# Sixteen steps of a gated delta rule reordered: groups of heads outside, chunks inside, unrolled

### What is the reference?

```python
x: (2, 512, 256); H = 16; HKV = 4; DK = DV = 128; HID = 256
qkv = silu(causal_dwconv(x @ qkv_w.T, conv_w))       # 4 taps along the sequence
q, k, v = split(qkv); k, v repeated for the 4 heads of each group
q = l2norm(q) * DK ** -0.5; k = l2norm(k)
alpha = exp(log_sigmoid(x @ gk_w.T) / 16); beta = sigmoid(x @ b_w.T)
def step(S, (q_t, k_t, v_t, a_t, b_t)):              # scan over 512 tokens, S starts at 0
    S = S * a_t
    delta = (v_t - k_t @ S) * b_t
    S = S + outer(k_t, delta)
    return S, q_t @ S
o = o * rsqrt(mean(o * o) + EPS) * out_norm_w * silu(x @ g_w.T)
x = layernorm(x + o @ o_w.T)
x = layernorm(x + (silu(x @ w_gate.T) * (x @ w_up.T)) @ w_down.T)
```

### Which lines change?

The steps now run group by group, with the four chunks of a group inside, fully unrolled. The weights of a group are loaded and split once, in its first step, 4 times in place of 16. The state is kept for one group only. In a first chunk, where the state is zero, its products, the scaling of the state and the part of O from it are left out. The output product of each step is added to the residual tile `x_res` by VectorE; the layernorms of the four chunks follow in the last group's steps. x is split once, whole, and tables are read in place. The last row of `x_T` halo widens a projection from 262 to 264 columns.

```diff
-HALO = TAPS - 1
+HALO = TAPS
         def schedule(eng, emit):
-            for j in range(HKV):
-                emit((0, j), (0, j + 1))
-            with eng.Fori(1, NC - 1) as c:
-                for j in range(HKV):
-                    emit((c, j), (c, j + 1))
-            for j in range(HKV):
-                emit((NC - 1, j), (NC - 1, j + 1) if j + 1 < HKV else None)
+            for step in range(STEPS):
+                emit(step, step + 1 if step < LAST else None)
...
 # TensorE
-                    for b in range(B):
+                    for b in range(B if has_state(chain) else 0):
                         bank = claim(f"KS{b}", chain, build)
-                        mm(bank[:], lhsT=kvT[p][:, 0, b], rhs=state[:, j, b], start=True, stop=True)\
+                        mm(bank[:], lhsT=kvT[p][:, 0, b], rhs=state[:, b], start=True, stop=True)\
                             .then_inc(ks_ready.sem, 1)
...
-                    for b in range(B):
+                    for b in range(B if has_state(chain) else 0):
                         for h in range(GRP):
                             last = mm(bankY[b][:, h * D:(h + 1) * D], lhsT=qT[p][:, h, b],
-                                      rhs=state[:, j, b, h * D:(h + 1) * D], start=True, stop=True)
+                                      rhs=state[:, b, h * D:(h + 1) * D], start=True, stop=True)
...
 # VectorE
+            def add_out(step):
+                c = chunk_of(step)
+                y_ready.wait(dve, step, 1)
+                if ends_rows(step) and c:
+                    dve.wait_ge(ln_done, c)
+                tt(out=lnb[:] if ends_rows(step) else x_res[:, c], in0=bankO[:].rearrange("p (b d) -> p b d", b=B),
+                   in1=x_res[:, c], op=ALU.add).then_inc(y_added.sem, 1)
+                if not ends_rows(step):
+                    return
...
+                if finish and last_step:
+                    add_out(last_step - 1)
...
-                        copy_build(nxt)
+                    if chain is None:
+                        split_x(XW, HALO + S, 2)
...
+                        if not has_state(chain):
+                            ts(R[:, b, 0], v_tok[p][:, b], -1.0, None, ALU.mult).then_inc(r_done.sem, 1)
+                            continue
...
+                            ts(O[:, b], bankH[b][:].rearrange("p (h t) -> p h t", h=GRP), -1.0, None, ALU.mult)\
+                                .then_inc(o_done.sem, 1)
+                            continue
...
+                            ts(state[:, b], bankY[b][:], -1.0, None, ALU.mult).then_inc(s_done.sem, 1)
+                            continue
...
 # GpSimd
-                if run:
-                    wg_hi_done.wait(pool, chain, 1)
+                if run and new_group(chain):
+                    wg_hi_done.wait(pool, group_of(chain), 1)
                     g_ready.wait(pool, last_step, 2)
                     tt(out=wg_lo[:], in0=wg_raw[:], in1=wg_hi[:], op=ALU.subtract).then_inc(wg_lo_done.sem, 1)
...
-                if finish:
-                    wo_hi_done.wait(pool, last_step, 1)
+                if finish and new_group(last_step):
+                    wo_hi_done.wait(pool, group_of(last_step), 1)
...
-                if has_next(build):
-                    w_low((build[0], build[1] + 1))
+                if has_next(build) and new_group(build + 1):
+                    w_low(build + 1)
```

More of the change, by code:

```diff
@@ L85, with __init__, group_of, chunk_of @@
 class Signal:
[L88 to L94, removed]
-    def wait(self, eng, step, k):
-        v = self.value(step, k)
-        if not isinstance(v, int) or v > 0:
-            eng.wait_ge(self.sem, v)
[L103 to L112, removed]
-def has_next(step):
[L117 to L131, removed]
+    def __init__(self, sem, per, given=None):
+        self.sem, self.per, self.given = sem, per, given
+    def wait(self, eng, step, k):
+        if self.given is None:
+            v = step * self.per + k
+        else:
+            v = sum(map(self.given, range(step))) * self.per + (k if step >= 0 and self.given(step) else 0)
+        if v > 0:
+            eng.wait_ge(self.sem, v)
+STEPS = HKV * NC
+LAST = STEPS - 1
+def group_of(step):
+    return step // NC
+def chunk_of(step):
+    return step % NC
+def has_state(step):
+    return chunk_of(step) > 0
+def has_next(step):
+    return step is not None and step < LAST
+def new_group(step):
+    return step is not None and step < STEPS and step % NC == 0
+def ends_rows(step):
+    return LAST - NC < step <= LAST
 def build_program(nc, xT, xtok, wqkvT, wgT, wgbT, convw, onw, owT, wgateT, wupT, wdownT, const, out):
@@ L156, in build_program @@
         beta = sb("beta", NC * TC)
[L158 to L161, removed]
+        x_hi, x_lo = (sb(n, KT, B, HALO + S, dtype=F32R) for n in ("x_hi", "x_lo"))
         qT2 = sb("qT", 2, GRP, B, P)
@@ L215, in build_program @@
             DT = step_sb("DT", B, GRP, P)
-            state = step_sb("state", HKV, B, GRP * D)
+            state = step_sb("state", B, GRP * D)
+            x_T = step_sb("x_T", KT, B, HALO + S)
         with ExitStack() as whole:
@@ L243, in halves, with tcol, trow @@
             return x.rearrange("p h (k t m) -> p (h k) t m", t=2, m=LEVELS[lv])[:, :, which, :]
[L245 to L251, removed]
+        def tcol(t, b, step, h):
+            c0 = (chunk_of(step) * B + b) * H + group_of(step) * GRP + h
+            return tabs[:, t, c0:c0 + 1]
+        def trow(t, b, step):
+            c0 = (chunk_of(step) * B + b) * H + group_of(step) * GRP
+            return tabs[:, t, c0:c0 + GRP]
         ld_x, ld_res, ld_gb, ld_cst, ld_small = (sem(n) for n in ("ld_x", "ld_res", "ld_gb", "ld_cst", "ld_small"))
@@ L257, in build_program @@
         su = {n: sem("su_" + n) for n in (
-            "gb", "z", "abs", "exp", "exp1", "ln", "lg0", "lg", "lgr", "lgh", "lgl", "beta", "cum", "tab", "w", "state", "pw", "one",
+            "gb", "z", "abs", "exp", "exp1", "ln", "lg0", "lg", "lgr", "lgh", "lgl", "beta", "cum", "tab", "w", "pw", "one",
             "strict")}
@@ L381, in emit @@
             def emit(chain, build):
-                if has_next(build):
[L384 to L389, removed]
+                if new_group(build) and group_of(build) + 1 < HKV:
+                    g = group_of(build)
+                    w_lo_done.wait(sp, g, 1)
+                    sp.dma_start(w_raw[:], wqkvT[:, g + 1]).then_inc(ld_w.sem, 16)
+                if new_group(chain) and group_of(chain) + 1 < HKV:
+                    g = group_of(chain)
+                    wg_lo_done.wait(sp, g, 1)
+                    sp.dma_start(wg_raw[:], wgT[:, g + 1]).then_inc(ld_wg.sem, 16)
+                if chain == LAST:
                     proj_ready.wait(sp, LAST, TILES)
-                    w_lo_done.wait(sp, LAST, 1)
+                    w_lo_done.wait(sp, HKV - 1, 1)
                     silu_done.wait(sp, LAST, 3)
@@ L395, in emit @@
                         sp.dma_start(place, w).then_inc(ld, 16)
[L396 to L401, removed]
+                if chain and new_group(chain - 1) and group_of(chain - 1) + 1 < HKV:
+                    g = group_of(chain - 1)
+                    wo_lo_done.wait(sp, g, 1)
+                    sp.dma_start(wo_raw[:], owT[:, (g + 1) * GRP:(g + 2) * GRP]).then_inc(ld_wo.sem, 16)
+            emit(None, 0)
             for b in range(B):
@@ L425, in claim @@
                         k += len(FILL)
-                        was_chain = None if is_step(chain, 0, 0) else before(chain)
+                        was_chain = None if chain == 0 else chain - 1
                         was_build = chain
@@ L431, in claim @@
                         for signal, step, n in consumed(FILL[k], was_chain, was_build):
-                            if step:
+                            if step is not None:
                                 signal.wait(pe, step, n)
@@ L441, in project @@
                 if tile == "k":
[L442 to L445, removed]
+                    pe.wait_ge(x_ready, 1 if build == 0 else 2)
+                    w_hi_done.wait(pe, group_of(build), 1)
+                    w_lo_done.wait(pe, group_of(build), 1)
+                t0 = chunk_of(build) * P
+                parts = [(w[:, k, m * P:(m + 1) * P], x[:, k, :, t0:t0 + XW])
+                         for k in range(KT) for w, x in ((w_hi, x_hi), (w_hi, x_lo), (w_lo, x_hi))]
                 for n, (w, x) in enumerate(parts):
@@ L450, in emit @@
             def emit(chain, build, tail=False):
-                last_step = before(chain) if chain else None
-                finish = last_step is not None and not is_step(last_step, 0, -1) and not is_step(chain, NC, 1)
+                last_step = chain - 1 if chain is not None else None
+                finish = chain is not None and 0 < chain <= STEPS
                 run = chain is not None and not tail
                 if run:
-                    p, j = chain[1] % 2, chain[1] % HKV
-                if build:
```

(128 more changed lines are left out.)

224 lines of the change are left out of this document (104 added, 120 removed).

### What does the profiler show before the change?

How to read it: one execution, slowest core, us unless ns; L and a number is a source line. 1 busy time by engine, 2 the same in 40 slices (tenths; PEclk the granted TensorE clock), 3 DMA queues, 4 the chain that set the end, 5 groups by cost and what they waited for, 6 DMA issues and landing times.

```text
span 874.5 us, 15961 instructions
## 1 busy us (share of the span) xinstructions
PE 725.4 (83%) x4598; PEld 620.5 (71%) x4598; DVE 713.6 (82%) x2115; ACT 519.6 (59%) x1647; POOL 529.9 (61%) x463
## 2 busy tenths in 40 slices
PE   5479879797879899897979797978798988968885
PEld 4467759595858687685768685957586867858885
DVE  3799998989989898989889999889898985645544
ACT  2346757666575857593757576665758575853221
POOL 4455857676576867585557576765868665523322
PEclk9579989898999988998889898989989899979898
DMA  7011010102010011102010101010110013000000
GB/s 245 5 56 37 25 61 25 61 25 61 25 54 32 28 35 30 57 26 64 25 60 26 60 26 60 26 61 25 47 38 26 1 49 145 25 0 7 8 11 25
DMA packets 10296, 37.33 MB, mean 43 GB/s; under 512 B 1376, under 2 KB 3424, under 8 KB 9696
## 3 DMA queue, kind: packets, MB, share of 16 engines
q1 hardware_dynamic: 10208, 36.28, 12.6%
HBM read 35.23 MB, written 1.05 MB: 41 GB/s over the span
## 4 chain that ended last, share of the span: by engine, by line
PE 46%; DVE 28%; issue 16%; POOL 6%; ACT 3%; DMA 1%; DVEq 0%; POOLq 0%; ACTq 0%; SPq 0%
DVE zprod L1063 8%; PE bank L487 6%; PE bank L447 5%; DVE conv L1037 5%; PE bank L622 4%; PE bank L629 4%; PE bank L475 3%; PE bank L468 3%; POOL sub L1399 3%; PE bank L518 3%; DVE zsub L1067 3%; PE bank L576 3%; PE bank L636 3%; PE bank L715 2%; PE bank L585 2%
## 5 line engine op out<-in xcount | busy, mean ns | idle before, releaser
L1063 DVE TENSOR_TENSOR zprod<-sub,zsub 128x20 f32<-128x20 f32 (+15 forms) x512 | 170.5, 372 | 19.1 <-POOL sub L1399 18.1
L1037 DVE SCALAR_TENSOR_TENSOR conv<-bank,w_conv,conv 128x256 f32<-128x256 f32 x288 | 130.1, 479 | 8.0 <-ACT conv L764 3.5
L1422 POOL TENSOR_TENSOR HT<-zsub,cst 128x512 f32<-128x512 f32 x32 | 38.4, 1220 | 147.9 <-DVE zsub L1067 147.9
L487 PEld LDWEIGHTS bank<-HT,W 128*128 128x128 f32 x768 | 93.5, 195 | 10.2 <-issue 7.5
L622 PE MATMUL bank<-wg_hi,xg_hi 128*128 128x512 f32 x64 | 34.7, 542 | 71.8 <-DVE OT_lo L1171 71.8
L487 PE MATMUL bank<-HT,W 128*128 128x64 f32 x768 | 93.2, 275 | 0.1
L764 ACT ACTIVATE conv<-bank,w_conv 128x256 f32<-128x256 f32 x96 | 45.5, 475 | 72.0 <-PE bank L447 71.7
L447 PE MATMUL bank<-xb_hi,w_hi 128*128 128x262 f32 x192 | 66.5, 346 | 18.6 <-POOL w_lo L1449 6.9
L1067 DVE TENSOR_REDUCE zsub<-zprod 128x4 f32<-128x20 f32 (+15 forms) x512 | 77.1, 187 | 0.5 <-DVE zprod L1063 0.5
L909 ACT ACTIVATE gated<-bank 128x512 f32<-128x512 f32 x32 | 21.1, 672 | 89.4 <-PE bank L622 89.4
L622 PEld LDWEIGHTS bank<-wg_hi,xg_hi 128*128 128x128 f32 x64 | 15.1, 236 | 80.1 <-DVE OT_lo L1171 78.0
(11 more groups left out here) (175 smaller groups left out, 2439.9 us busy)
## 6 DMA issues: line engine op xcount, KB each, us to landing
w_raw<-wqkvT SPq DMA_DIRECT2D x16, 768.0 KB, 4.3
wg_raw<-wgT SPq DMA_DIRECT2D x16, 512.0 KB, 3.5
wo_raw<-owT SPq DMA_DIRECT2D x16, 512.0 KB, 3.5
x_T<-xT SPq DMA_DIRECT2D x1, 1030.0 KB, 4.9
x_res<-xtok SPq DMA_DIRECT2D x2, 512.0 KB, 6.3
ff_all<-wgateT SPq DMA_DIRECT2D x1, 1024.0 KB, 5.7
ff_all<-wupT SPq DMA_DIRECT2D x1, 1024.0 KB, 8.8
ff_all<-wdownT SPq DMA_DIRECT2D x1, 1024.0 KB, 10.8
```

The source lines that it names most:

```text
L487: last = mm(bankH[b][:, h * HALF:(h + 1) * HALF], lhsT=W[:, lv, b, h], rhs=halves(HT[:, b, h:h + 1], lv, 1), start=True, stop=True)
L1037: stt(out=conv[:, m], in0=view[:, :, HALO - i:XW - i], scalar=w_conv[:, bj * TILES + m, TAPS - 1 - i:TAPS - i], in1=conv[:, m], op0=ALU.mu ...
L1063: tt(out=zprod[:, b, :, 0:t + 1], in0=sub[:, b, :, t, 0:t + 1], in1=zsub[:, b, :, 0:t + 1], op=ALU.mult).then_inc(z_prod.sem, 1)
```

### How fast was the old version?

| | |
|---|---|
| time, median of 3 | 877.52 us |
| span of the profiled execution | 874.5 us |
| PE, DVE, ACT, POOL busy | 725.4, 713.6, 519.6, 529.9 us |
| chain that ended last: PE, DVE, issue, POOL | 46%, 28%, 16%, 6% |
| 34 to 720 us (the steps): PE busy | 582.6 of 686 us |
| granted clock, 34 to 75 us; 75 to 118 us | 0.75; 1.00 |
| state products on kT (L585), 64 matmuls | 30.3 us |
| R from them on DVE (L1146), 128 operations | 34.6 us |
| DVE sum of a 128x512 PSUM bank with a 128x512 tile (L1200) | 681 ns |
| low parts on POOL: w_lo, wo_lo, wg_lo, 16 each | 55.0, 39.9, 38.3 us |
| OT_lo of four steps in the chain of waits starts at | 306.71, 353.89, 397.71, 447.85 us |

### Faster or slower?

Run time went down by 9.7%.

The changed kernel takes 790.53 us (median of 4 runs, 788.57 to 792.65) against 877.5 us: a ratio of 0.9031, 95% interval 0.8997 to 0.9064, 87 us less. The profiled execution has a span of 789.1 us, 85.4 less than the 874.5 of before.

What follows compares the result with a forecast made beforehand. The prediction took TensorE and VectorE to bound the steps in turns, with TensorE as the floor. Its terms, 55 + 18 + 12 - 8 - 3 + 4 = 78 us saved, gave 799 us, range 776 to 823.

Steps and rivals of the forecast that it cites:

- VectorE held by GpSimd: In the steps, VectorE's 128x8 products stand still during GpSimd's long weight subtractions; about 74 us lost in 16 steps.
- Its size: Keeping GpSimd's weight subtractions in 4 of 16 steps frees about 55 us, nearly all on the path, since TensorE waits.
- lighter weight work and a better clock: Less weight work on ScalarE and GpSimd, and a better kept clock (0.91 before), counted together as 4 us gained.
- State products left out in the first chunks: In four first chunks TensorE drops 15 us of state products and VectorE most of 34.6/4 us in R; together 18 us.
- Copies and loop turns: Copies at the starts of three later chunks and the loop turns go: 4 us each, 12 us in all.
- Twelve sums into the residual: VectorE adds 12 sums of 0.68 us each, counted as 8 us against the gain.
- Layernorms gathered at the end: Layernorms gathered at the end, before the feed-forward, cost about 3 us against the gain.
- The slower side: TensorE, its pauses gone, gets clock 0.75; step work stretches to about 690 us, kernel about 900; chance of slower 0.03.

### Why was the prediction right, and which terms of it were not?

The forecast was 799 us with a range of 776 to 823; it took 790.5. The mechanism was right. That the sum came within 9 us is in part luck: terms that gave nothing and terms that gave more than their length offset each other.

- **VectorE held by GpSimd, the main cause.** The forecast said that VectorE stands still in its substitution (short 128x8 products) while GpSimd subtracts the high part of the weights from them to get the low part, that TensorE waits behind it, and that 12 of 16 steps would be rid of this. That is the measured cause: with nothing changed in the old kernel but GpSimd's three subtractions, cut short in 12 steps, it took 792.7 us (ratio 0.9058, 0.9026 to 0.9089), against 790.5 us for the whole change (0.9031, 0.8997 to 0.9064). With subtractions of two of the old sizes put back at the old places of the changed kernel, on data that nobody needs, it took 854.1 us, 63.5 more; moved to where VectorE works mostly from PSUM they cost 13 us. The Trainium skill, "SBUF — State Buffer", section "SBUF: two separate sides", calls the pair of ports that VectorE and GpSimd share an exclusive lock, held for the whole instruction by whichever starts first, a GpSimd operation or a VectorE operation that has two SBUF inputs (against a GpSimd operation that reads SBUF) or runs in a two-port mode. The traces agree for two inputs: in the changed kernel two such products of 128x8 elements, begun at 311.70 us, were through only at 315.09, as GpSimd's 3.48 us subtraction ended at 314.98. A VectorE operation on two elements of one SBUF tensor was held too, 2.06 us; in which mode it ran no trace shows.
- **Its size was set too low, 55 us.** Cutting the projection and output weights' subtractions alone gave 75 us. The forecast priced the hold by its length. But TensorE had idled behind it, 71.8 us over 14 waits, some 5 us each, and then ran at the lower clock: matmuls of 0.40 us took 0.63. With these two subtractions cut short the same 4598 matmuls took 699.0 us in place of 725.4, at a granted clock of 0.957 in place of 0.908. The wait for VectorE gave back 59.4 us, the clock 26.4, and a wait for another product of VectorE, the values, took 8.3. A further 4 us had been set aside for lighter weight work and a better clock; the gate weights' subtraction alone, cut in addition, took the ratio from 0.9146 to 0.9058, about 8 us.
- **State products left out in the first chunks, 18 us: wrong.** With them put back the changed kernel took 788.6 us (ratio 0.8997, 0.8938 to 0.9057), no slower. Their 3.9 us a step of TensorE time were not on the path: the next 16 matmuls wait for a product that GpSimd makes behind its coefficients, and start at the same place of the step with the state products or without them (13.76 and 13.78 us behind the same earlier matmul). Without them TensorE waits 2.4 us there and then runs these 16 in 3.65 us in place of 2.02, at a granted clock of 0.76 in place of 1.00. The failed step is to have taken busy time of the busiest engine for time on the path.
- **Copies and loop turns, 12 us: not borne out for the turns.** The old kernel with its loop over the steps written out took 873.0 us against 875.2 (ratio 0.9983, 0.995 to 1.0016). What the copies of x and of the tables cost was not measured by itself. A trace allows an estimate of all that a chunk start brought: in the old kernel with GpSimd's three subtractions cut short, OT_lo of the steps that begin the last two chunks comes 44.0 and 40.6 us behind the one ahead, where in the other steps of those chunks, the last two steps aside, it takes 37.9 to 38.8. That is 2 to 6 us each for the copies and the layernorm of the chunk before together, so this term may be about right, by another part than the loop turns.
- **Twelve sums into the residual, 8 us against.** No run took them out. In the trace of the changed kernel the sum at 333.14 us ends at 333.82 and VectorE then waits 0.43 us for a TensorE product anyway, so there part of it filled a wait.
- **Layernorms gathered at the end, 3 us against: the right sign, but 6.3 us.** From the next to last step's output to the last one's (the starts of its low part, OT_lo) it was 21.5 us before, 753.52 to 775.05, and is 27.8 now, 661.90 to 689.71. The chain of waits of the changed kernel has the layernorm of the second chunk in it, as it ran beside the end of the last step:

```profile
669.63 2.56 POOL gated L1412 x2
672.18 2.24 POOL lnmv L1417
674.42 0.07 issue
674.49 0.71 POOL lnrs L1419
675.20 0.07 issue
675.27 1.04 POOL x_res L1421
```

  ScalarE's squares of O, which the last finish needs, stand in its program behind the high part of that chunk's x: this ran at 677.51 us, once x_res was there, and the squares from 679.81, though O was ready at 670.44. TensorE idled 10.4 us behind them, where it had idled 8.1 before.
- **The slower side** was a TensorE left at a clock of 0.75 once its pauses were gone. The opposite came: its pauses were what had cost it the clock, and the granted clock over the run rose from 0.908 to 0.941. With unused subtractions put back at the old places, and the pauses with them, it was 0.918.

### What carries over to other kernels?

When a tiny VectorE operation takes microseconds, look at what GpSimd runs at that moment: here the two did not overlap where VectorE had both tensors in SBUF, and in one case with a single SBUF tensor, and moving GpSimd's work beside VectorE's PSUM operations took four fifths of the cost away without taking any work away. A pause of TensorE costs more than its length when the clock falls behind it, and work taken from TensorE gives nothing where it only turns into a pause. Price a saving by the wait that ends last in that stretch, and cut the suspected operation short in the old kernel before building the reorder: here that alone gave nearly the whole gain, 792.7 us against 790.5.

### What was not expected of the hardware?

Leaving TensorE without work for 2.4 us in a first chunk made the 16 matmuls behind it take 3.65 us in place of 2.02: with the wait, the 3.9 us of removed products came back whole. And the holding goes both ways: in the kernel before, while VectorE ran a 2.44 us subtraction on two SBUF tiles from 751.16 us, a GpSimd subtraction that usually takes 2.4 us took 4.43. GpSimd, then VectorE:

```profile
751.41 4.43 POOL L1414 TENSOR_TENSOR wo_lo<-wo_raw,wo_hi 128x1024 fp32r<-128x1024 f32 x1
...
751.16 2.44 DVE L1268 TENSOR_TENSOR ff_lo<-ff_all,ff_hi_gate 128x2048 fp32r<-128x2048 f32 x1
```
